# Eight instead of twelve query groups in two passes, in a fused attention and ternary MLP kernel on eight cores

## The chip, the cores and the metric

One Trainium2 chip, all 8 cores, one launch. Each core works on one of eight sequences (4096 tokens of 1024 features) with its own copy of all weights; the cores exchange nothing. The time is that of the slowest core, in device microseconds (us). Engines: TensorE (PE), VectorE (DVE), ScalarE (ACT), GpSimd (POOL) and SyncE (SP), which issues DMAs.

## The reference

Layer norm of x, then x + attention + MLP, on the same normalised input. The attention has 8 heads of 256, with keys and values made from a latent of 64 that all heads share, and no mask. The MLP has weights rounded to -1, 0 or 1 by their mean magnitude and activations rounded to 8 bits by each token's maximum.

```python
xn = layernorm(x)                              # x: (8, 4096, 1024)
q = (xn @ Wq.T).reshape(b, t, 8, 256)
kv_latent = xn @ Wkv_down.T                    # 64 wide
k = (kv_latent @ Wk_up.T).reshape(b, t, 8, 256)
v = (kv_latent @ Wv_up.T).reshape(b, t, 8, 256)
attn = softmax(einsum('bqhd,bkhd->bhqk', q, k) * 256 ** -0.5)
a = einsum('bhqk,bkhd->bqhd', attn, v).reshape(b, t, 2048) @ Wo.T
# bitlinear(x, w) = act_quant(x) @ weight_quant(w).T
#   weight_quant(w): s = 1 / mean|w|;       clip(round(w * s), -1, 1) / s
#   act_quant(x):    s = 127 / max|x| (row); clip(round(x * s), -128, 127) / s
m = bitlinear(silu(bitlinear(xn, w_gate)) * bitlinear(xn, w_up), w_down)
y = x + a + m
```

## The kernel before

The key projection is folded into the queries and the value projection into the output weight, so attention runs in the latent of 64: scores are products over 64 rows, and values are 64 wide with a column of ones for the softmax's sum. After a first part (norm, transposed tokens, latents, first queries: `PRO` steps) everything runs along one list of **positions** from `FIRST` = 64 on. Each engine's program is a loop over positions; at each it does, in a fixed order, what tables such as `ABS_ACT`, `TERN`, `WD_ROUND`, `UNIT` hold for that position. Semaphores tie the engines together, and each engine's order is fixed. A position has no set duration.

Along the positions run four things:

- **Two-pass groups** (`NW` of them, 64 positions each). A group is 512 queries of two heads. `pair` (L687) makes scores of 128 queries by 512 keys for two heads, VectorE takes the maxima (`pair_max`, L899), one every second position. `LAG` = 72 positions later TensorE makes the transposed scores with the maximum already subtracted (L823), ScalarE takes the exponential (L1223), one a position, and TensorE multiplies by the values (L836). Sums and reciprocals go through DMAs and end in GpSimd's `head_end` (L1361).
- **Units** (the other queries). A tile of 128 queries has 32 units (8 heads, 4 blocks of 1024 keys), a unit every second position from `LATE0` on: two score matmuls (L863), VectorE's negated maximum (`block_max`, L957), ScalarE's exponential (L1172). A DMA transpose from SyncE turns two units at once (`turn`, L555), and eight small matmuls (L849) multiply by the values some 13 positions later. GpSimd joins four units (`row_join`, L1377 on). The scores of pairs and of units share two pairs of PSUM banks, in turn.
- **The weights.** First magnitude sums, 96 loads of 512 KB (`ABS_LOAD`), two of three summed by ScalarE (L1127) and one by VectorE (L932). Then 32 slabs of gate and up weights of 1 MB (`SLAB_LOAD`, from GpSimd): GpSimd rounds two halves (L1326, L1328) and writes one (L1344), VectorE writes the other (`slab_out`, L939). Last 32 slabs of down weights of 512 KB (`WD_LOAD`, L531, from SyncE): GpSimd rounds (`down_round`), VectorE writes (`down_out`, L946). A load waits until its buffer, one of three, was written out.
- **The token loop** (`token_products`): per 128 tokens 64 products for gate (L764), 64 for up (L775), 8 for the attention's output (L790), 64 for down (L799), 6400 in all. `QUOTA` says how many are due by each position: none before `G0`, then 5980 evenly up to `END_A` less a pause of 12 positions, then 8 a position. The first gate's tanh waits for all the weights.

The count of due products grows so:

```python
per = QUOTA_A / (END_A - G0 - PAUSE)
elif g >= G0:
    if 128 <= done and paused < PAUSE: paused += 1
    else: done += per
```

With `NW` = 12, `LATE0` is 842, `G0` 844 and `END_A` 2143. On SyncE and on VectorE the orders at one position are: SyncE: `q_load`, `abs_load`, `wd_load`, the sums' DMAs, `qd_load`, `turn`, `x_turn`, `h_turn`. VectorE: `block_max`, `row_least`, `row_inverse`, `pair_max`, the weights' steps, then the token loop's. GpSimd takes the weights first and the rows of units after them.

Of the kernel before, what the change touches and what calls it, by code (L numbers as in the profile page):

```python
# [48 lines left out]

LAG = 72  # L50
FIRST = 64
NW = 12
NT2 = 2 * NW
LATE0 = 64 * NW + LAG + 2
NU = 32 * (NTC - NW)
NROW = NU // 4
PV_LAG = 13
G0 = LATE0 + 2
END_A = LATE0 + 2 * NU + PV_LAG + 8
PAUSE = 12  # L60
QUOTA_A = 5980
# [11 lines left out]
def ffn_quota():  # L73

    done, g, out = 0.0, 0, []
    per = QUOTA_A / (END_A - G0 - PAUSE)
    paused = 0
    while done < 6400:
        if g >= END_A:
            done += TAIL  # L80
        elif g >= G0:
            if 128 <= done and paused < PAUSE:
# [38 lines left out]
def by_position(pairs):  # L121
    out = {}
    for g, e in pairs:
        out.setdefault(g, []).append(e)
    return out
# [19 lines left out]
MISC_G += [(Q_AT[i], ("q",) + Q_JOBS[i]) for i in range(30)]  # L145
MISC_G += [(160 + 2 * i, ("mc", i)) for i in range(8)]
MISC_G += [(64 * (n + 1) + 3, ("bias", n)) for n in range(NW)]
MEAN_G = (277, 508, 740)
MISC_G += [(MEAN_G[s], ("mean", s)) for s in range(3)]
MISC = by_position(MISC_G)  # L150


def abs_at(j):
    if j < 32:
        return 156 + (15 * j) // 4
    return 277 + (73 * (j - 32)) // 10 if j < 64 else 508 + (73 * (j - 64)) // 10


SLAB_G = [283 + (146 * s) // 10 if s < 16 else 516 + (146 * (s - 16)) // 10 for s in range(32)]

SLABS = [(s, half, c) for s in range(2) for half in range(2) for c in range(8)]


def wd_tern_at(i):
    return 746 + (28 * i) // 10

# [3 lines left out]
ABS_LOAD = by_position((FIRST if j < 3 else max(FIRST, abs_at(j - 3) + 1), j) for j in range(96))  # L172
WD_ROUND = by_position((wd_tern_at(i), i) for i in range(32))
WD_OUT = by_position((wd_tern_at(i) + 3, i) for i in range(32))
WD_LOAD = by_position((742 + 2 * i if i < 3 else wd_tern_at(i - 3) + 4, i) for i in range(32))
TERN = by_position((SLAB_G[i] + 3 * (1 - k), (i, k)) for i in range(32) for k in (1, 0))
TERN_OUT = by_position((SLAB_G[i] + 4, i) for i in range(32))
SLAB_LOAD = by_position((200 + i if i < 2 else SLAB_G[i - 2] + 8, i) for i in range(32))
WO_LOAD = by_position((94 + 7 * i, i) for i in range(8))
Q_LOAD = by_position((64 * n - 46, n) for n in range(3, NW))  # L180
Q_STORE = by_position((Q_AT[i] + 3, i) for i in range(30))
# [61 lines left out]
def build(known):  # L243
# [20 lines left out]
    q_d = dram("q_d", [512, T])  # L264
    u_d = dram("u_d", [512, NW * 128])
    u2_d = dram("u2_d", [T, 512])
# [3 lines left out]
    with contextlib.ExitStack() as ctx:  # L270
# [604 lines left out]
        def vector_program(ve):  # L875
# [173 lines left out]
            for g in range(FIRST, POS):  # L1049
# [8 lines left out]
                for s in range(3):  # L1058
                    if g == MEAN_G[s] - 2:
                        weights_sum(s)  # L1060
# [477 lines left out]
```

## Time and profile before

| | |
|---|---|
| median of 3 runs | 2862.06 us (2852.98 to 2927.17) |
| profiled execution, its own time | 2849.48 us |
| its span on the slowest core (4) | 2847.9 us |
| spans of the eight cores | 2819.2 to 2847.9 us |
| busy: TensorE, VectorE, ScalarE, GpSimd | 88%, 73%, 59%, 33% |
| DMA moved | 412.67 MB, 145 GB/s |

The span runs from the first to the last instruction of one core. Busy shares are means over the span. TensorE's matmuls overlap in their recorded times, so a group's sum can exceed its share. All rows are of core 4. Since the positions are passed in order by every engine, the count of an operation that comes once in so many positions tells how many positions a stretch of time holds.

### The profile page before, as it was taken

How to read it: one execution, taken by the hardware profiler on the slowest of the kernel's cores; microseconds unless marked ns; L12 is line 12 of the kernel's file. 1: busy time of each engine (PE TensorE's matmuls, PEld its weight loads, DVE VectorE, ACT ScalarE, POOL GpSimd, SP SyncE). 2: the span in 40 equal slices, each digit the busy share in tenths (PEclk: the TensorE clock that was granted, in tenths of full speed). 3: DMA queues.
4: the chain of work that ended last, by engine and by line, in shares of the span. 5: the costliest groups of instructions: out<-in, count | busy, mean ns of one | idle time of the engine just before them, and what ended most of it. 6: DMA issues, size and time to landing. Idle time of an engine off the chain costs nothing.

```text
span 2847.9 us, 54496 instructions; the slowest of 8 cores (2819.2 to 2847.9 us)
## 1 busy us (share of the span) xinstructions
PE 2506.8 (88%) x15822; PEld 1070.3 (38%) x15942; DVE 2065.4 (73%) x2864; ACT 1670.9 (59%) x2453; POOL 941.6 (33%) x1313
## 2 busy tenths in 40 slices
PE   4698888988838999999999889999998999999998
PEld 2233222222213444444444444444444444444443
DVE  6755899888547777777777777777777777777753
ACT  4366888788725556555555555555555565555531
POOL 6211067666762223222222222222222222222220
PEclk9699999899969999999999999999999999999999
DMA  9444777666558777887777677777786777787732
GB/s 234 104 74 109 206 185 211 189 192 182 149 140 133 137 138 132 142 144 151 149 142 139 131 132 144 139 146 151 140 151 130 141 140 138 146 151 151 136 80 71
DMA packets 933950, 412.67 MB, mean 145 GB/s; under 512 B 887680, under 2 KB 888832, under 8 KB 929568
## 3 DMA queue, kind: packets, MB, share of 16 engines
q1 hardware_dynamic: 901168, 306.53, 56.4%
q0 software_dynamic: 32496, 102.64, 13.2%
q8 instruction: 141, 2.31, 0.3%
q14 instruction: 145, 1.19, 0.1%
HBM read 180.52 MB, written 24.82 MB: 72 GB/s over the span
## 4 chain that ended last, share of the span: by engine, by line
PE 48%; DVE 19%; issue 16%; ACT 8%; DMA 4%; POOL 4%; DVEq 1%; ACTq 0%; SPq 0%; POOLq 0%; another core or an unknown queue 0%
PE psF L799 12%; PE psF L764 8%; PE psF L775 8%; DVE smf L957 7%; PE psF L863 4%; PE psF L823 4%; DVE smf L899 3%; PE psF L849 3%; PE psF L836 3%; ACT stg L1199 2%; PE psF L687 2%; PE psF L662 2%; ACT ptb L1172 2%; DVE stg L1011 2%; ACT stg L1205 2%
## 5 line engine op out<-in xcount | busy, mean ns | idle before, releaser
L1172 ACT ACTIVATE ptb<-psF,smf 128x1024 bf16<-128x1024 f32 x640 | 710.5, 1112 | 755.3 <-DVE smf L957 750.6
L957 DVE TENSOR_REDUCE smf<-psF 128x1 f32<-128x1024 f32 x640 | 778.9, 1218 | 174.4 <-PE psF L863 172.8
L775 PE MATMUL psF<-w,xr 128*128 128x512 fp8e4 x2048 | 532.5, 382 | 25.4 <-DVE stg L1000 24.9
L899 DVE TENSOR_REDUCE smf<-psF 128x2 f32<-128x1024 f32 x384 | 457.4, 1219 | 122.0 <-PE psF L687 117.7
L799 PE MATMUL psF<-w,stg 128*128 128x512 fp8e4 x1984 | 505.5, 390 | 33.1 <-DVE stg L1000 32.8
L764 PE MATMUL psF<-w,xr 128*128 128x512 fp8e4 x2048 | 533.2, 382 | 0.0
L1223 ACT ACTIVATE ptb<-psF 128x512 bf16<-128x512 f32 x768 | 418.1, 606 | 131.7 <-PE psF L823 122.1
L1377 POOL TENSOR_TENSOR osb<-osb,smf 128x260 f32<-128x260 f32 x160 | 98.9, 618 | 728.8 <-ACT osb L1186 725.5
L1000 DVE SCALAR_TENSOR_TENSOR stg<-stg,psF 128x512 f32<-128x512 f32 x256 | 175.3, 685 | 220.4 <-ACT stg L1199 219.4
L823 PE MATMUL psF<-tb,lat_b 65*128 65x512 bf16 (+1 forms) x747 | 294.6, 398 | 44.6 <-ACT ptb L1223 42.4
L863 PE MATMUL psF<-lat_b,qd_b 64*128 64x512 bf16 x1280 | 253.4, 391 | 61.8 <-ACT ptb L1172 53.0
L849 PEld LDWEIGHTS psF<-latv_b,tb 128*128 128x128 bf16 x5120 | 244.5, 99 | 154.7 <-issue 8.7
L836 PE MATMUL psF<-ptb,latv_b 128*128 128x512 bf16 x743 | 282.8, 395 | 10.7 <-ACT ptb L1223 6.2
L775 PEld LDWEIGHTS psF<-w,xr 128*128 128x128 bf16 x2048 | 177.7, 98 | 247.9 <-issue 86.3
L799 PEld LDWEIGHTS psF<-w,stg 128*128 128x128 bf16 x1984 | 173.5, 99 | 258.9 <-issue 106.5
L849 PE MATMUL psF<-latv_b,tb 128*128 128x65 bf16 x5120 | 262.8, 194 | 4.2 <-DVE stg L1011 2.8
L764 PEld LDWEIGHTS psF<-w,xr 128*128 128x128 bf16 x2048 | 179.6, 98 | 218.4 <-issue 51.5
L1405 POOL TENSOR_SCALAR stg<-stg 128x1024 bf16<-128x1024 f32 x128 | 134.0, 1047 | 241.7 <-ACT stg L1205 232.6
L687 PE MATMUL psF<-lat_b,tb 64*128 64x512 bf16 x768 | 156.8, 405 | 56.9 <-DVE smf L899 45.7
L1199 ACT ACTIVATE stg<-psF,smf 128x512 f32<-128x512 f32 x256 | 174.2, 680 | 51.5 <-PE psF L764 51.5
L1205 ACT ACTIVATE stg<-stg,smf 128x1024 f32<-128x1024 f32 x128 | 142.1, 1140 | 75.4 <-DVE smf L1033 75.4
L1011 DVE TENSOR_TENSOR stg<-psF,stg 128x512 f32<-128x512 f32 x256 | 175.1, 684 | 7.7 <-PE psF L775 3.6
(109 smaller groups left out, 2183.1 us busy)
## 6 DMA issues: line engine op xcount, KB each, us to landing
stg<-WdT SPq DMA_DIRECT2D x64, 512.0 KB, 4.8
xr<-x POOLq DMA_DIRECT2D x33, 512.0 KB, 4.6
stg<-x SPq DMA_DIRECT2D x32, 512.0 KB, 7.1
stg<-WgT SPq DMA_DIRECT2D x32, 512.0 KB, 5.2
stg<-WgT POOLq DMA_DIRECT2D x16, 1024.0 KB, 7.8
stg<-WuT SPq DMA_DIRECT2D x32, 512.0 KB, 5.3
stg<-WuT POOLq DMA_DIRECT2D x16, 1024.0 KB, 6.9
stg<-x POOLq DMA_DIRECT2D x31, 512.0 KB, 6.2
```

The costliest lines, as they stand in the source:

```text
L764: m = pe.matmul(fbank(gate_use(u)), xqT[tc % 2][:, dc * 128:(dc + 1) * 128], wg8[:, dc * NI + isl * 512: dc * NI + (isl + 1) * 512], start ...
L775: m = pe.matmul(fbank(up_use(u)), xqT[tc % 2][:, dc * 128:(dc + 1) * 128], wu8[:, dc * NI + isl * 512: dc * NI + (isl + 1) * 512], start=( ...
L799: m = pe.matmul(fbank(down_use(t, n)), src[:, ic * 128:(ic + 1) * 128], wd8[:, ic * D + n * 512: ic * D + (n + 1) * 512], start=(ic == 0), ...
L823: pe.matmul(bank(s2_bank(g2)), latE[half][0:rows, kt * 128:(kt + 1) * 128], qe(n, half)[0:rows, :], start=True, stop=True).then_inc(*p_s2. ...
L836: pe.matmul(bank(6), latv(hu % 2, kt), pT[(32 * hu + kt) % 12], start=(kt == 0), stop=(kt == 31)).then_inc(*p_pv.up((hu, kt)))
L849: m = pe.matmul(bank(6)[:, (v % 4) * 65:(v % 4 + 1) * 65], pt[(v // 2) % 3][:, o:o + 128], latV[:, (v % 4) * 8 + i, LR:2 * LR + 1], start= ...
L863: m = pe.matmul(bank(b + part), qd[(v // 8) % 2][r:r + LR, h * 128:(h + 1) * 128], latE[part][r:r + LR, k:k + 512], start=True, stop=True)
L899: ve.tensor_reduce(mx[n % 2].rearrange("pp (x c) -> pp c x", c=8)[:, c, j * 2: j * 2 + 2], bank(slot_bank["s1", k1], 2).rearrange("pp (h k ...
L957: ve.tensor_reduce(negu[:, v % 32:v % 32 + 1], bank(slot_bank["unit", v], 2), axis=AX.X, op=ALU.max, negate=True).then_inc(*v_unit.up(v))
L1011: ve.tensor_tensor(h32[:, isl * 512:(isl + 1) * 512], fbank(up_use(u)), th[u % 2], op=ALU.mult).then_inc(*v_mul.up(u))
L1172: ac.activation(pr[r % 3][:, o:o + 1024], bank(slot_bank["unit", v], 2), AF.Exp, bias=negu[:, v % 32:v % 32 + 1]).then_inc(*a_unit.up(v))
L1223: ac.activation(pT[g2 % 12], bank(s2_bank(g2)), AF.Exp).then_inc(*a_exp.up(g2))
```

## The change

`NW` goes from 12 to 8. So 8 groups (the first 1024 tokens) go the two-pass way, and 24 tiles of 32 units the other; `LATE0` becomes 586 and `END_A` stays 2143. `G0` becomes `LATE0 + 128` = 714. The tables of the weights' positions change: magnitudes from 72 and one every 5.75 positions later on, slabs from 186 and one every 11.5, down slabs from 558 and one every 4.5. Nothing else is edited.

```diff
-NW = 12
+NW = 8
...
-G0 = LATE0 + 2
+G0 = LATE0 + 128
...
-MEAN_G = (277, 508, 740)
+MEAN_G = (180, 366, 552)
...
 def abs_at(j):
     if j < 32:
-        return 156 + (15 * j) // 4
-    return 277 + (73 * (j - 32)) // 10 if j < 64 else 508 + (73 * (j - 64)) // 10
+        return 72 + (32 * j) // 10
+    return 178 + (575 * (j - 32)) // 100 if j < 64 else 364 + (575 * (j - 64)) // 100
...
-SLAB_G = [283 + (146 * s) // 10 if s < 16 else 516 + (146 * (s - 16)) // 10 for s in range(32)]
+SLAB_G = [186 + (115 * s) // 10 if s < 16 else 372 + (115 * (s - 16)) // 10 for s in range(32)]
...
 def wd_tern_at(i):
-    return 746 + (28 * i) // 10
+    return 558 + (45 * i) // 10
...
-WD_LOAD = by_position((742 + 2 * i if i < 3 else wd_tern_at(i - 3) + 4, i) for i in range(32))
+WD_LOAD = by_position((552 + 2 * i if i < 3 else wd_tern_at(i - 3) + 4, i) for i in range(32))
...
-SLAB_LOAD = by_position((200 + i if i < 2 else SLAB_G[i - 2] + 8, i) for i in range(32))
+SLAB_LOAD = by_position((168 + i if i < 2 else SLAB_G[i - 2] + 8, i) for i in range(32))
```

SyncE's queue, before, where the last loads of down weights (L531) end and the first transposes of units (L555) begin; L567, L572 and L579 are the sums of a two-pass half group on their way, L542 the queries of a tile's head pair, L586 the transpose of x:

```order
L579 DMA tb<-rec_d 64x512
L531 DMA stg<-WdT 128x1024 x4
L586 DMA_TRANSPOSE xr<-xr 128x8x128
L542 DMA qd_b<-q_d 64x2x128 x2
L567 DMA smf<-tb 128x1x4
L542 DMA qd_b<-q_d 64x2x128 x2
L572 DMA rec_d<-smf 128x4
L555 DMA_TRANSPOSE tb<-ptb 128x16x128
L579 DMA tb<-rec_d 64x512
L555 DMA_TRANSPOSE tb<-ptb 128x16x128 x3
```

The same place of the changed kernel, from the first transpose on:

```order
L555 DMA_TRANSPOSE tb<-ptb 128x16x128
L531 DMA stg<-WdT 128x1024
L579 DMA tb<-rec_d 64x512
L555 DMA_TRANSPOSE tb<-ptb 128x16x128
L531 DMA stg<-WdT 128x1024
L555 DMA_TRANSPOSE tb<-ptb 128x16x128
L531 DMA stg<-WdT 128x1024
L555 DMA_TRANSPOSE tb<-ptb 128x16x128
L542 DMA qd_b<-q_d 64x2x128 x2
L531 DMA stg<-WdT 128x1024
```

Before, no load of weights stood behind a transpose; now one stands between nearly every two of them.

TensorE, before, from the last two-pass matmuls into the first units:

```order
L836 MATMUL psF<-ptb,latv_b 128x512 x3
L863 MATMUL psF<-lat_b,qd_b 128x512 x2
L764 MATMUL psF<-w,xr 128x512 x2
L863 MATMUL psF<-lat_b,qd_b 128x512 x2
L764 MATMUL psF<-w,xr 128x512 x6
L775 MATMUL psF<-w,xr 128x512 x3
```

TensorE of the changed kernel, the same place:

```order
L836 MATMUL psF<-ptb,latv_b 128x512 x3
L863 MATMUL psF<-lat_b,qd_b 128x512 x16
L849 MATMUL psF<-latv_b,tb 128x65 x16
L863 MATMUL psF<-lat_b,qd_b 128x512 x2
L849 MATMUL psF<-latv_b,tb 128x65 x16
L863 MATMUL psF<-lat_b,qd_b 128x512 x6
```

The gate products (L764) that stood between the first units are gone from here; they come in 64 units later.

VectorE of the changed kernel, where the units' maxima (L957) begin:

```order
L946 TENSOR_SCALAR w<-stg 128x1024 x6
L957 TENSOR_REDUCE smf<-psF 128x1
L946 TENSOR_SCALAR w<-stg 128x1024
L957 TENSOR_REDUCE smf<-psF 128x1
L953 RECIPROCAL smf<-smf 128x4
L957 TENSOR_REDUCE smf<-psF 128x1
```

Before, all 32 of the down weights' writes (L946) stood ahead of the first L957; now 6 do, and 26 lie among the first 64 units.

## Rows read from the trace of the kernel before

**Rows 1.** The page, part 1: busy time and share of the span by engine.

```profile
PE 2506.8 (88%) x15822; PEld 1070.3 (38%) x15942; DVE 2065.4 (73%) x2864; ACT 1670.9 (59%) x2453; POOL 941.6 (33%) x1313
```

**Rows 2.** Table by stage: length; busy PE, PEld, DVE, ACT, POOL; clock; DMA share; GB/s.

```profile
127.00:286.00 159.00, 144.93 (x706) 52.94 (x718) 82.13 (x72) 98.46 (x185) 25.48 (x40) 0.95 0.40 85
286.00:535.00 249.00, 218.52 (x989) 69.98 (x1008) 225.15 (x216) 217.02 (x417) 130.16 (x115) 0.99 0.76 202
...
786.00:834.00 48.00, 11.88 (x34) 3.78 (x35) 13.13 (x25) 8.66 (x15) 39.30 (x31) 0.57 0.53 153
834.00:2724.00 1890.00, 1735.21 (x12148) 787.07 (x12204) 1413.44 (x2090) 1070.28 (x1343) 491.22 (x898) 0.98 0.75 140
2724.00:2847.00 123.00, 114.89 (x583) 52.80 (x585) 48.64 (x80) 25.83 (x33) 21.78 (x31) 0.99 0.31 74
```

**Rows 3.** Stretches, the two-pass maxima (L899) alone: length, busy, count.

```profile
127.00:286.00 159.00, 78.06 (x64) 0.95 0.40 85
286.00:535.00 249.00, 189.52 (x161) 0.99 0.76 202
```

**Rows 4.** The same of the units' maxima (L957).

```profile
834.00:2724.00 1890.00, 777.39 (x639) 0.98 0.75 140
```

**Rows 5.** Waits, 780 to 834 us: us in total, times, longest.

```profile
DVE w L946 <- POOL stg L1328: 41.4, 15, 4.9
...
PE psF L823 <- ACT ptb L1223: 36.3, 1, 36.3
```

**Rows 6.** Timeline, 1500 to 1512 us: start, duration, what.

```profile
1499.83 0.39 PE L764 MATMUL psF<-w,xr 128*128 128x512 fp8e4 x1
...
1510.06 2.12 PE L799 MATMUL psF<-w,stg 128*128 128x512 fp8e4 x9
```

**Rows 7.** Table of stretches, 400 to 500 us; columns as in rows 2.

```profile
400.00:500.00 100.00, 89.74 (x413) 29.04 (x421) 93.88 (x90) 87.94 (x169) 72.95 (x64) 1.00 0.77 206
```

**Rows 8.** Groups by line, 400 to 500 us: busy, mean ns, idle before.

```profile
L939 DVE TENSOR_SCALAR w<-stg 128x1024 fp8e4<-128x1024 f32 x10 | 9.9, 990 | 1.4 <-POOL stg L1328 1.4
L932 DVE TENSOR_REDUCE smf<-stg 128x1 f32<-128x1024 f32 x6 | 7.3, 1209 | 0.0
...
L1223 ACT ACTIVATE ptb<-psF 128x512 bf16<-128x512 f32 x136 | 73.4, 603 | 12.0 <-PE psF L823 10.7 <-remote 0.3
L1127 ACT ACTIVATE stg<-stg 128x1024 f32<-128x1024 f32 x13 | 13.7, 1052 | 0.0
...
L1326 POOL TENSOR_SCALAR stg<-stg,smf 128x1024 f32<-128x1024 f32 x19 | 22.0, 1156 | 2.6 <-POOL stg L1328 1.8 <-POOL tb L1361 0.4
L1328 POOL TENSOR_SCALAR stg<-stg 128x1024 f32<-128x1024 f32 x19 | 20.3, 1068 | 3.4 <-POOL stg L1326 3.4
L1344 POOL TENSOR_TENSOR w<-stg,smf 128x1024 fp8e4<-128x1024 f32 x10 | 19.9, 1993 | 1.5
L1361 POOL TENSOR_TENSOR tb<-tb 64x512 bf16<-64x512 f32 x5 | 6.5, 1301 | 17.8 <-DMA tb<-rec_d 17.6
```

**Rows 9.** DMA view, 1200 to 2400 us: queue totals; issues to landing in us.

```profile
q1 hardware_dynamic: 540896, 136.03, 66.3%
...
tb<-ptb SPq DMA_TRANSPOSE x203, 4.5
```

**Rows 10.** DMA view, 480 to 530 us: packets, MB, share of 16 engines.

```profile
q1 hardware_dynamic: 2189, 5.10, 39.1%
q0 software_dynamic: 740, 5.27, 34.3%
```

**Rows 11.** The page's costliest groups: busy, mean ns, idle before, releaser.

```profile
L1172 ACT ACTIVATE ptb<-psF,smf 128x1024 bf16<-128x1024 f32 x640 | 710.5, 1112 | 755.3 <-DVE smf L957 750.6
...
L863 PE MATMUL psF<-lat_b,qd_b 64*128 64x512 bf16 x1280 | 253.4, 391 | 61.8 <-ACT ptb L1172 53.0
```

**Rows 12.** Groups by line, 786 to 834 us, VectorE: the down weights' writes.

```profile
L946 DVE TENSOR_SCALAR w<-stg 128x1024 fp8e4<-128x1024 f32 x14 | 10.4, 742 | 36.8 <-POOL stg L1328 36.8
```

**Rows 13.** Table of stretches, 900 to 920 us; columns as in rows 2.

```profile
900.00:920.00 20.00, 18.03 (x126) 8.08 (x124) 14.36 (x20) 9.23 (x14) 5.28 (x10) 1.00 0.93 156
```

## Prediction, made before the changed kernel ran

> **What bounds the kernel now.** I read the profile from the stages inwards, because the share of busy time is a mean over stages with different limits: TensorE shows 88% busy over the span, VectorE 73%, GpSimd 33% [rows 1]. The table by stage comes next [rows 2]. Its borders are the times at which the row maxima of VectorE reach certain positions: position 64 at 127 us, 192 at 286, 512 at 535, 842 at 834 and the last unit (2120) at 2724. In it the reader is to see three regimes. From 286 to 535 us, in the two-pass attention, TensorE, VectorE and ScalarE are all 87 to 90% busy. From 786 to 834 us TensorE works 11.88 us of 48. From 834 us to the end of the attention it works 1735 us of 1890, and no other engine comes near. Then 123 us of token products alone.
>
> The counts of the maxima turn time into positions [rows 3, 4]: a maximum in the two-pass part stands for two positions, so 127 to 286 us is 64 maxima or 1.24 us a position, and 286 to 535 is 161 maxima or 0.773. In the last part a unit is two positions: 639 units in 1890 us is 2.957 us a unit, 1.478 a position.
>
> Why is TensorE idle before 834? The waits of 780 to 834 us say it [rows 5]: VectorE waited 41.4 us for GpSimd's rounding of the down weights (L1328), and TensorE stood once for 36.3 us. That wait is put down to ScalarE's exponential, but VectorE, which does the maximum of the first unit, is the engine behind it: its program has `down_out` ahead of `block_max`. So about 48 us are lost because the 32 slabs of `Wd` end after the two-pass attention.
>
> Why 1.478 us a position later? The products follow each other every (2.12 - 0.39)/8 = 0.216 us, from one row of nine [rows 6]. Today 5980 products are spread over 2143 - 844 - 12 = 1287 positions, 4.647 each. So a unit carries 9.29 products, 2.01 us, and its own two score matmuls and eight value matmuls. TensorE's order is full; it, not a wait, sets the pace.
>
> **The change, part by part.** A group and a tile take 64 positions each, and 12 + 20 is 8 + 24, so `END_A` stays at 2143. Four groups leave the two-pass way and four tiles of 32 units are added. What moves is where position 842 (now 586) lies, where the products start (844, now 714) and how dense the weights are.
>
> *Positions 64 to 192.* Magnitude sums now begin at 72, not 156, about 25 more of them here, 17 on ScalarE at 1.05 us and 8 on VectorE at 1.21 us [rows 8]. The two engines work 98 and 82 us of these 159, TensorE 145 [rows 2], so nearly all of it lies beside TensorE's work. I take 4 us, bounds 0 and 15 (what is hidden is 28 us of engine time, half of which would show if the cover went). Position 192 at 290 us.
>
> *Positions 192 to 512.* A slab comes every 11.5 positions instead of 14.6, a magnitude every 5.75 instead of 7.3. In 400 to 500 us, 136 exponentials are 136 positions, with VectorE busy 93.9, ScalarE 87.9, GpSimd 73.0 us, DMA 0.77 [rows 7, 8]. The denser rate adds per 136 positions 2.5 slabs and 5.1 magnitudes. VectorE: 2.5 x 0.99 + 1.7 x 1.21 = 4.5 us, to 98.4. ScalarE: 3.4 x 1.05 = 3.6, to 91.5. GpSimd: a slab is 2 x (1.156 + 1.068) + 1.993 = 6.44 us, so 2.5 of them are 16, to 89; it also waits 17.6 us there for the spread reciprocals (L1361), and its program cannot go around that wait. 89 + 17.6 = 107 us for 136 positions is 0.78 a position, against 0.735 now. If GpSimd's wait shrinks as GpSimd itself gets late, nothing is lost; if not, 320 x 0.05 = 16 us. I take 16, because `slab_out` stands in VectorE's order ahead of the next maximum; bounds 0 and 50. The upper one is what 320 positions cost more if they run at 0.93, a third of the way from 0.773 to the 1.24 of the first part. Position 512 at 535 + 4 + 16 = 555 us.
>
> *Positions 512 to 586.* No more maxima, only exponentials at 73.4/136 = 0.54 us [rows 8]: 74 of them are 40 us, and GpSimd's last three slabs and seven down rounds are worth 5 more. Position 586 at 600 us.
>
> *Positions 586 to 714: the new stage,* 64 units with no products and 26 of the 32 down slabs beside them. The idle 48 us are gone, since units now run while weights are made. What bounds it must be bounded from rows of other stages. VectorE: 64 x 1.217 + 26 x 0.742 = 97 us [rows 4, 12]. GpSimd: 26 x 2.2 and the row joins, under 100. From the DMA side: in 1200 to 2400 us queue 1 was busy 66.3% for 136.03 MB, 796 us, nearly all transposes, so one transpose of a pair of units (0.524 MB) holds the 16 engines 3.07 us [rows 9]. A plain 512 KB load, from 10.37 MB in 73.4% of 50 us, holds them 1.86 us [rows 10]. The stage needs 29 transposes landed and 23 loads of `Wd`: 29 x 3.07 + 23 x 1.86 + some 4 for queries and x = 136 us. The fullest 20 us that I found show a share of 0.93 [rows 13], so 136/0.93 = 146 us, 2.3 us a unit. I take 146; below stands 100 (VectorE), above 189 (today's unit with products). In SyncE's order each load now stands between two transposes, and a load waits for `down_out` of three slabs before: a late GpSimd thus holds the transposes, the value matmuls behind them, and so the units. Position 714 at 746 us.
>
> *Positions 714 to 2121.* 5980/(2143 - 714 - 12) = 4.220 products a position, 0.427 fewer, worth 0.427 x 0.216 = 0.092 us. So 1.386 instead of 1.478: 1407 x 1.386 = 1950 us. VectorE works 1413 us of 1890 now, 2.21 a unit [rows 2]; it then needs 1.22 + 0.99 x 4.220/4.647 = 2.12 of the new 2.77, so TensorE stays the bound. The DMA share of 0.75 goes to 0.80 at most (0.75 x 2.957/2.77).
>
> *The rest* keeps its 124 us. Sum: 746 + 1950 + 124 = **2820 us** of span against 2848, 1.0% less. Balance: 48 us of idle and four groups' work saved before, 64 units' own work carried in the open, 20 us given to denser weights. The profiled execution took 2849.5 us, 13 below the median 2862; I add about half of that and forecast **2828 us**.
>
> One rule of the Trainium skill would move the stage at 586. Its page Advanced Engine Details and Errata, section X-Bar Transpose (TRN2), says that transposing DMAs run as fast as regular ones. The trace disagrees, 3.07 against 1.86 us for equal bytes [rows 9, 10]. By that rule the stage's DMA would be about 100 us and VectorE its bound.
>
> **The rivals.**
> *A: the stage at 586 is not bound by DMA.* With transposes at 1.86 us the need is 29 x 1.86 + 43 + 4 = 101 us. Units then go by VectorE (1.52 with its share of the weights) or by the two pairs of score banks, (0.39 + 1.22 + 1.11)/2 = 1.36 us [rows 11] with value matmuls in between: I take 1.75 a unit, 112 us, 34 less than forecast: 2794. With the denser weights before it hidden as well, 20 us more: 2774. For it: a transpose lands after 4.5 us [rows 9], and the order leaves eight positions. Against: the 3.07 us. Chance 0.21.
> *B: the weights crowd out the attention.* GpSimd's waits stretch 192 to 512 to its upper bound and the new stage to 165 us: + 34 + 19, so 2881. For it: GpSimd waits in every window; a late slab stops VectorE. Against: VectorE waited only 1.4 us for it in 400 to 500 us (the row of L939) [rows 8]. Chance 0.14.
> *C, the other side: fewer products do not shorten a position.* If units are set by the ring of banks, transposes and ScalarE and not by TensorE's order, 1407 positions keep 1.478 us: + 130, so 2958, slower. It equals today's median at 1.410 us a position and is 2% slower from 1.451 on. For it: ScalarE waits 750.6 us for the maxima, so each unit's chain is tight [rows 11]. Against: TensorE is busy 92% there [rows 2]. Chance 0.12.
>
> **How the numbers follow.** The forecast has 0.53, A 0.21, B 0.14, C 0.12. The range leaves out C and the fastest part of A: 2780 to 2886. A measurement of this kernel tells apart about 2%, that is below 2805 and above 2919. Faster is most of A and a little of the forecast, 0.21; slower is most of C, 0.11; the same 0.68.
>
> **What would show it.** TensorE idle before the first product shrinks from 48 us to little. First unit near 600 us, first gate product near 746, DMA share near 0.9 between. 2.77 us a unit after that. Magnitudes ahead of 192 cost nothing visible. Wrong if the new stage takes under 120 or over 175 us, or if units later need 2.85 us or more.

## The result and the profile after

The changed kernel takes 2914.52 us as a median of 4 runs (2907.8 to 2955.23), the one before 2860.78. The ratio is 1.0189, 95% interval 1.0154 to 1.0225: it is slower by about 1.9%, where I had forecast 1.2% less, and 2914.5 us lies above my range of 2780 to 2886. The interval leaves no doubt that it is slower, but not that it is slower by the 2% that I had set as what can be told apart. (Single runs of either kernel in which one die ran at a lower clock are left out of the ratio.)

The profiled execution has a span of 2911.3 us on core 4. The page's busy row, beside [rows 1]:

```profile
PE 2458.6 (84%) x16317; PEld 1077.0 (37%) x16422; DVE 2079.4 (71%) x2916; ACT 1685.9 (58%) x2373; POOL 982.4 (34%) x1429
```

TensorE does 48 us less than before and is busy for a smaller share. The table by stage, with columns as in [rows 2]; the borders are now positions 64, 192, 510 (the last two-pass maximum), 586 (the first unit), 714 (the first products), 2120 (the last unit) and the end:

```profile
131.00:305.00 174.00, 146.70 (x716) 54.16 (x730) 92.44 (x87) 117.99 (x223) 28.93 (x44) 0.96 0.70 168
305.00:585.00 280.00, 235.01 (x973) 71.04 (x993) 232.78 (x222) 215.82 (x409) 212.97 (x184) 0.89 0.79 213
585.00:647.00 62.00, 40.66 (x156) 15.26 (x157) 12.37 (x21) 43.21 (x86) 48.20 (x40) 0.85 0.54 162
647.00:800.00 153.00, 66.99 (x595) 34.66 (x594) 102.37 (x131) 79.09 (x94) 87.73 (x113) 0.51 0.95 200
800.00:2788.00 1988.00, 1791.41 (x12850) 814.65 (x12906) 1500.07 (x2187) 1152.08 (x1444) 521.63 (x968) 0.98 0.75 142
2788.00:2911.00 123.00, 112.98 (x574) 51.93 (x576) 48.41 (x79) 23.70 (x31) 20.21 (x29) 0.98 0.32 75
```

The fourth row is the new stage. TensorE is busy 67 of 153 us, the granted clock is 0.51, which is its lower level of 1.2 GHz (at 2.4 GHz it reads 1), and the DMA engines are at 0.95. In the second row GpSimd is busy 76%, against 52% in [rows 2].

The units' maxima alone, the counterpart of [rows 4], for the last 1988 us of the attention:

```profile
800.00:2788.00 1988.00, 855.76 (x703) 0.98 0.75 142
```

That is 2.828 us a unit or 1.414 a position, against 1.478 before and 1.386 forecast.

Core 4, stage by stage, in us. The last two columns are means over the eight cores, from the start times of the same maxima on each:

| positions (after) | forecast | core 4 | mean after | mean before |
|---|---|---|---|---|
| 64 to 192 | 163 | 173 | 173.5 | 157.0 |
| 192 to 510 | 263 | 281 | 274.5 | 251.2 |
| 510 to 586 | 47 | 62 | 65.3 | |
| 586 to 714 | 146 | 153 | 149.6 | |
| 714 to 2120 | 1949 | 1988 | 1987.5 | |
| 2120 to the end | 124 | 123 | 123.3 | 123.3 |

The forecasts of 263 and 47 are my 265 and 45 with the border at 510. The misses on core 4 are 10, 18, 15, 7 and 39 us, and the last of them is the largest. Core 4 also reaches position 64 at 131 us instead of 127; the means of the cores there are 128 and 129, so that is scatter.

Where TensorE waits in the long stage is in the stretch 1200 to 2400 us of core 4: first the row of the stretch, with columns as in [rows 2], then waits as engine and line, releaser, us in total, times, longest. Before:

```profile
1200.00:2400.00 1200.00, 1110.16 (x7793) 503.64 (x7829) 895.97 (x1323) 679.37 (x854) 313.22 (x576) 0.98 0.76 142
PE psF L790 <- DVE stg L1011: 27.3, 16, 2.4
PE psF L863 <- ACT ptb L1172: 25.6, 36, 2.1
PE psF L799 <- DVE stg L1000: 24.0, 16, 2.9
```

After:

```profile
1200.00:2400.00 1200.00, 1091.08 (x7817) 496.35 (x7850) 905.91 (x1323) 696.06 (x872) 314.48 (x584) 0.98 0.76 144
PE psF L863 <- ACT ptb L1172: 74.2, 84, 3.5
PE psF L799 <- DVE stg L1000: 25.4, 18, 2.6
```

TensorE is idle 109 of these 1200 us instead of 90. The scores of a unit (L863) wait three times as long for the exponential that frees their banks, while the wait of the attention's output (L790) is gone.

### The profile page after: what moved, and what is told of

The parts are those of the page before. It is cut to its first block, busy times and chain, and to the rows that moved or that the text cites. A ratio compares the mean times of both kernels' runs of the same rounds, so it can differ in the third digit from the quotient of the medians.

```text
span 2911.3 us, 55355 instructions; the slowest of 8 cores (2893.9 to 2911.3 us)
## 1 busy us (share of the span) xinstructions
PE 2458.6 (84%) x16317; PEld 1077.0 (37%) x16422; DVE 2079.4 (71%) x2916; ACT 1685.9 (58%) x2373; POOL 982.4 (34%) x1429
## 3 DMA queue, kind: packets, MB, share of 16 engines
q1 hardware_dynamic: 1037488, 340.06, 61.1%
## 4 chain that ended last, share of the span: by engine, by line
PE 44%; DVE 17%; issue 16%; ACT 8%; DMA 7%; POOL 3%; SPq 3%; DVEq 1%; ACTq 0%; another core or an unknown queue 0%; POOLq 0%
PE psF L799 11%; PE psF L764 8%; PE psF L775 8%; DVE smf L957 7%; PE psF L863 5%; PE psF L849 3%; ACT ptb L1172 3%; DVE stg L1011 2%; PE psF L823 2%; SPq L555 2%; ACT stg L1205 2%; ACT stg L1199 2%; PE psF L836 2%; PE psF L662 2%; DMA tb<-rec_d 1%
## 5 line engine op out<-in xcount | busy, mean ns | idle before, releaser
L1172 ACT ACTIVATE ptb<-psF,smf 128x1024 bf16<-128x1024 f32 x768 | 852.8, 1113 | 866.7 <-DVE smf L957 831.0
L957 DVE TENSOR_REDUCE smf<-psF 128x1 f32<-128x1024 f32 x768 | 934.9, 1219 | 225.2 <-PE psF L863 222.9
L764 PE MATMUL psF<-w,xr 128*128 128x512 fp8e4 x2048 | 538.0, 382 | 1.3 <-DVE stg L1011 1.2
L863 PE MATMUL psF<-lat_b,qd_b 64*128 64x512 bf16 x1536 | 315.3, 407 | 197.7 <-ACT ptb L1172 184.2
L899 DVE TENSOR_REDUCE smf<-psF 128x2 f32<-128x1024 f32 x256 | 305.1, 1220 | 109.2 <-PE psF L687 107.7
L849 PEld LDWEIGHTS psF<-latv_b,tb 128*128 128x128 bf16 x6144 | 298.2, 101 | 226.6 <-issue 67.6
L849 PE MATMUL psF<-latv_b,tb 128*128 128x65 bf16 x6144 | 323.2, 198 | 41.9 <-DMA tb<-ptb 41.3
L1223 ACT ACTIVATE ptb<-psF 128x512 bf16<-128x512 f32 x512 | 281.2, 605 | 114.1 <-PE psF L823 103.0
L764 PEld LDWEIGHTS psF<-w,xr 128*128 128x128 bf16 x2048 | 176.7, 98 | 215.8 <-issue 57.0
L863 PEld LDWEIGHTS psF<-lat_b,qd_b 64*128 64x128 bf16 x1536 | 80.5, 93 | 391.4 <-issue 373.6
L823 PE MATMUL psF<-tb,lat_b 65*128 65x512 bf16 (+1 forms) x497 | 202.1, 410 | 6.4 <-ACT ptb L1223 5.3
L836 PE MATMUL psF<-ptb,latv_b 128*128 128x512 bf16 x495 | 193.9, 407 | 6.2 <-ACT ptb L1223 3.9
```

What stands on the lines that cost most here:

```text
L764: m = pe.matmul(fbank(gate_use(u)), xqT[tc % 2][:, dc * 128:(dc + 1) * 128], wg8[:, dc * NI + isl * 512: dc * NI + (isl + 1) * 512], start ...
L823: pe.matmul(bank(s2_bank(g2)), latE[half][0:rows, kt * 128:(kt + 1) * 128], qe(n, half)[0:rows, :], start=True, stop=True).then_inc(*p_s2. ...
L836: pe.matmul(bank(6), latv(hu % 2, kt), pT[(32 * hu + kt) % 12], start=(kt == 0), stop=(kt == 31)).then_inc(*p_pv.up((hu, kt)))
L849: m = pe.matmul(bank(6)[:, (v % 4) * 65:(v % 4 + 1) * 65], pt[(v // 2) % 3][:, o:o + 128], latV[:, (v % 4) * 8 + i, LR:2 * LR + 1], start= ...
L863: m = pe.matmul(bank(b + part), qd[(v // 8) % 2][r:r + LR, h * 128:(h + 1) * 128], latE[part][r:r + LR, k:k + 512], start=True, stop=True)
L899: ve.tensor_reduce(mx[n % 2].rearrange("pp (x c) -> pp c x", c=8)[:, c, j * 2: j * 2 + 2], bank(slot_bank["s1", k1], 2).rearrange("pp (h k ...
```

## The experiments

Every time below that is called a mean is over the eight cores. Between positions 970 and 2120 all kernels run units and products only, so "a position" below is the mean over these 1150 positions unless another border is named; it is 1.482 us in the kernel before and 1.408 in the changed one. Three more kernels with the code of before in this stretch give 1.482 to 1.483, four more with that of the changed kernel 1.406 to 1.410. Each mean is from one execution.

### What a lighter position costs

The kernel before with the changed kernel's products per position:

```diff
-QUOTA_A = 5980
+QUOTA_A = 5431
```

> The kernel before with QUOTA_A 5431 instead of 5980: 4.220 products a position instead of 4.647 up to position 2143, the other 549 added to the tail of 8 a position. All else is as before, so this is the changed kernel's later rate alone. Theory 1 (TensorE's order sets the pace, 0.216 us a product): positions 842 to 2120 take 1.386 us each, 1771 us instead of 1890, as the prediction had it. Theory 2 (part of the pace is the ring of score banks, so a lighter position is not shorter by the full price): 1.41 to 1.42 us each, as in the changed kernel, 1802 to 1815 us, and TensorE waits more for ScalarE's exponential of the units (L863) than the 53 us of before. Either way the 549 products come back in the tail, at 0.22 to 0.29 us each.

2887 us, beside 2851 for the kernel before on the same chip. Units of core 4, 995 us to 2613 us:

```profile
995.00:2613.00 1618.00, 699.59 (x576) 0.99 0.78 144
```

576 units in 1618 us are 1.405 us a position; the mean of the cores is 1.407, that of the changed kernel 1.408. Positions 842 to 2120 took 1801 us. So the rate of the changed kernel's long stage follows from its 4.220 products alone, and theory 2 holds. TensorE waits for the exponential as in the changed kernel:

```profile
PE psF L863 <- ACT ptb L1172: 80.1, 79, 3.3
PE psF L799 <- DVE stg L1000: 24.7, 18, 2.6
```

Here it helps to split a position into TensorE's busy and idle time, as means over the cores from 970 to 2120. In the kernel before they are 1.376 and 0.106 us, in this run 1.276 and 0.131, in the changed kernel 1.278 and 0.130. TensorE's own time fell by 0.10 us, no less than 0.427 products at my 0.216 us (0.092). But 0.025 us of idle time came in beside it, and that is what was missing from the forecast.

The 549 products took 90 us out of the positions (0.165 each) and put 131 us into the tail (0.238 each). This shows that moving products from the positions into the tail is a loss by itself.

### More products a position

The changed kernel with a fuller quota:

```diff
-QUOTA_A = 5980
+QUOTA_A = 6300
```

> The changed kernel with QUOTA_A 6300 instead of 5980: 4.446 products a position from 714 on, and 100 instead of 420 in the tail of 8 a position. By the slope between the kernel before and the first experiment (0.165 us a product) a position takes 1.413 + 0.226 x 0.165 = 1.450 us and 1406 of them 52 us more; the tail of 123 us falls by 320 x 0.24 to 0.29 = 77 to 93 us. The span falls by 25 to 40 us. If TensorE's own 0.216 us a product rules, the gain is 8 to 24 us.

2880.7 us; the mean span falls from 2902 to 2874. 714 to 2120 took 41 us more (2028), the tail 64 less (58.9). A product more costs (1.442 - 1.408)/0.226 = 0.15 us in a position and 0.20 in the tail. The span is in the expected band, both parts are smaller than I wrote. The idle time of a position falls back from 0.130 to 0.108 us: the added products go in part where TensorE had waited.

### The exponential, the maximum, and both, halved

These cut the ring that a unit's banks go round: scores, maximum, exponential, next scores. The first run:

```diff
-ac.activation(pr[r % 3][:, o:o + 1024], bank(slot_bank["unit", v], 2), AF.Exp,
+ac.activation(pr[r % 3][:, o:o + 512], bank(slot_bank["unit", v], 1), AF.Exp,
```

> The changed kernel with the units' exponential over 512 of 1024 keys (the other half of each row keeps stale values): 1.11 us becomes about 0.6, which shortens only the ring maximum, exponential, freed bank, next scores. TensorE's work is the same. Theory ring (TensorE waits for the exponential, and that wait, 74 us of 1200, is what keeps the later positions at 1.414 us instead of the 1.386 of its own work): 714 to 2120 takes 1.38 to 1.39 us a position, about 1945 us instead of 1988, and TensorE's wait before L863 falls below 30 us of 1200. Rival (VectorE, whose bursts of token work delay the maximum): 1.40 or more. The stage 586 to 714 is bound by DMA and stays at 145 to 153 us.

The run takes 2833 us. 714 to 2120 fell from 1988 to 1921 us, more than expected, and the wait before L863 to 42.1 us of 1200, less than expected. The cause was in the ring or in ScalarE's queue, but not only there. The same cut in the kernel before:

> The kernel before with the units' exponential over 512 of 1024 keys (stale values in the other half). It asks whether the ring of score banks already cost something at 4.647 products a position, where I took TensorE's order as full at 1.478 us. If it was full: 842 to 2120 stays within 10 us of 1891. If the ring was in the pace there too, as in the changed kernel, where the same cut took 1988 to 1921 us: 1840 to 1870 us.

The run takes 2794 us. 842 to 2120 fell from 1891 to 1825 us, further than either of my bands. So the position was not full in the kernel before either: 66 us of it hung on the exponential's length. Waits of core 4, 1200 to 2400 us:

```profile
PE psF L790 <- DVE stg L1011: 23.3, 18, 2.8
PE psF L799 <- DVE stg L1000: 19.8, 15, 2.5
PE psF L863 <- ACT ptb L1172: 14.5, 19, 1.7
```

With the exponential short, what remains are waits for VectorE. Therefore the maximum next:

```diff
-ve.tensor_reduce(negu[:, v % 32:v % 32 + 1], bank(slot_bank["unit", v], 2), axis=AX.X, op=ALU.max,
+ve.tensor_reduce(negu[:, v % 32:v % 32 + 1], bank(slot_bank["unit", v], 1), axis=AX.X, op=ALU.max,
```

> The changed kernel with the units' maximum over 512 of 1024 keys (so the softmax is shifted by another value and may be off): 1.22 us becomes about 0.7. Theory VectorE (its queue is what TensorE's waits grow from): 842 to 2120 falls by more than the exponential's cut gave (1.411 to 1.366 us a position), to 1.34 to 1.35. If the ring's length alone counts, the same 0.5 us less gives the same 1.36 to 1.37.

> The kernel before with the same cut. Theory VectorE: 842 to 2120 at 1.42 to 1.43 us a position or less, and the difference to the run before is then near 0.216 x 0.427 = 0.092. If the slope is not VectorE's: the difference stays at 0.06 to 0.07.

And both cuts in either kernel:

> The changed kernel with maximum and exponential over 512 of 1024 keys. The ring of score banks is then about 1.1 us shorter for each unit, and VectorE and ScalarE lighter. TensorE should be 96% busy or more, and a position should take what its order takes: 4.220 x 0.216 + (0.32 + 0.5)/2 = 1.32 us, 1.33 with the clock's dips.

> The kernel before with the same two cuts. If a product's own price is 0.216 us when nothing else is in the way, 4.647 products give 1.41 to 1.42 us, 0.092 more than in the run before this one. If the difference stays at 0.06 to 0.07, the low price of a product is TensorE's own (its order hides part of the other matmuls), and my 0.216 was wrong as a marginal price from the start.

These four take 2768, 2739, 2733 and 2704 us, in the order of their expectations.

| us a position, 970 to 2120 | before (4.647) | after (4.220) | difference | per product |
|---|---|---|---|---|
| as they are | 1.482 | 1.408 | 0.074 | 0.17 |
| exponential halved | 1.431 | 1.363 | 0.068 | 0.16 |
| maximum halved | 1.396 | 1.312 | 0.084 | 0.20 |
| both halved | 1.367 | 1.287 | 0.080 | 0.19 |

TensorE's part of these positions, busy and idle us as means over the cores, with the granted clock:

| | before: busy, idle, clock | after: busy, idle, clock |
|---|---|---|
| as they are | 1.376, 0.106, 0.981 | 1.278, 0.130, 0.987 |
| exponential halved | 1.357, 0.075, 0.993 | 1.272, 0.091, 0.989 |
| maximum halved | 1.348, 0.047, 0.998 | 1.258, 0.054, 0.996 |
| both halved | 1.345, 0.022, 0.999 | 1.255, 0.032, 0.997 |

The maximum's 0.5 us are worth 0.09 us a position, the exponential's 0.05. That fits VectorE, with 1.22 us a unit and the token loop's work in the same order, as the heavier link, and with the maximum halved the two kernels differ by 0.084 us, nearer to the 0.092 that I had for that theory than to 0.06 to 0.07. Both together give 0.12. Most of this is idle time; the rest is busy time that shrinks at equal work, while the clock goes from 0.98 to 1.00. The levels of the last four runs are 0.03 to 0.05 below what I had written. TensorE is then almost always busy; the stretch 1200 to 2400 us of core 4, the kernel before with both halved and the changed one with both halved:

```profile
1200.00:2400.00 1200.00, 1181.58 (x8486) 542.61 (x8485) 750.39 (x1443) 565.53 (x927) 340.32 (x623) 1.00 0.83 153
```

```profile
1200.00:2400.00 1200.00, 1173.34 (x8621) 538.65 (x8620) 751.98 (x1447) 575.09 (x957) 343.40 (x641) 1.00 0.87 159
```

At 98% busy 0.427 products are worth 0.080 us, 0.19 each. Neither of the two ways that I wrote for the last run came out: 0.080 lies between 0.06 to 0.07 and 0.092. The second table shows why. TensorE's busy time differs by 0.090 us, 0.21 a product, close to my 0.216; even here 0.010 us of idle time comes back as positions get lighter. In the kernels as they are it is 0.024. So 0.216 was about right as TensorE's own price, and the shortfall is waiting.

### The magnitudes ahead of 192

```diff
-        return 156 + (15 * j) // 4
+        return 72 + (32 * j) // 10
```

> The kernel before with one part of the change: the first 32 magnitudes at 72 + 3.2j instead of 156 + 3.75j. It tells what the 15 us between positions 64 and 192 of the changed kernel are (159 us before, 174 after). If the magnitudes cost them: 170 to 174 us here too. If they are the first slab, whose rounding on GpSimd stands at position 186 and waits for the last query product at 191, it stays at 159 to 163 us here, since the slabs are at their old places.

The run takes 2853 us. Positions 64 to 192 took 169.0 us as a mean, against 157.0. The magnitudes thus cost 12 of the changed kernel's 16.5 us. Its first slab is left for the other 4.5: GpSimd waits there 6.4 us for the last query product, but the slab was not moved alone. In this run the 12 us come back, since 192 to 510 takes 239.3 us instead of 251.2 (251 to 258 in five kernels with the old weights): the magnitudes are gone from there. In the changed kernel others have taken their place. The chip ran core 4 so:

```profile
132.00:302.00 170.00, 144.54 (x708) 53.31 (x721) 89.66 (x80) 114.31 (x216) 25.44 (x40) 0.96 0.61 151
```

TensorE's work is the 144.9 us of [rows 2], in 170 us instead of 159. The cover that I had counted on was not there. Its waits for ScalarE's copies of the queries (L1140) ahead of the pairs' scores (L687) grow most; before, 127 to 286 us:

```profile
PE psF L687 <- ACT qd_b L1140: 2.4, 3, 1.2
```

With the early magnitudes, 132 to 302 us:

```profile
PE psF L687 <- ACT qd_b L1140: 5.1, 6, 2.2
PE psF L687 <- ACT osb L1140: 4.9, 4, 2.0
```

ScalarE and VectorE have room, but the order is fixed: a copy that TensorE needs soon comes out late when magnitudes stand before it.

### The weights' density alone

The kernel before with `NW` = 12 and `G0` = `LATE0` + 2, and with all the changed positions of the weights; against the changed kernel:

```diff
-NW = 8
+NW = 12
...
-G0 = LATE0 + 128
+G0 = LATE0 + 2
```

> The kernel before (twelve groups, products from position 844) with all of the changed kernel's weight positions. It takes crowding alone. Theory crowding: positions 192 to 512 take 275 to 285 us as in the changed kernel (249 before), and 512 to 586 are slow too. Rival (the changed kernel's loss there comes from something else in it): 249 to 260 us. The weights end at position 700, long before 842, so the 48 us in which TensorE waited before the first product should be gone: position 842 at 800 to 815 us instead of 834, and the span 15 to 35 us below that of before if the crowding costs 30 us.

2831.6 us beside 2850.6 for the kernel before on that chip. 192 to 510 took 264.1 us as a mean, so my band of 275 to 285 was too high. The changed kernel and six variants with its code up to position 510 took 266 to 275 us, 270 as their mean; the kernel before and four variants with its code there took 251 to 258, 254 as their mean. The scatter of this stage is thus some 4 us to either side, and the denser weights cost 16 us in the changed kernel and 10 in this run. On the cores of the kernel before this stage takes 241 us at a granted clock of 1.00 and up to 268 us at 0.87, and the kernels with the dense weights show mean clocks of 0.92 to 0.94 there, against 0.95 to 0.97 with the old ones. So part of the 16 us goes with the lower clock; whether that is a cause or a result of TensorE's waits no run here shows. 510 to 586 says nothing here, since maxima go on. The idle time before the first product is gone. Core 4, 764 us (position 766) to 809 (842):

```profile
764.00:809.00 45.00, 41.35 (x160) 15.34 (x163) 5.35 (x15) 41.56 (x81) 7.73 (x8) 0.92 0.17 44
```

TensorE is busy 41 of 45 us, where it took 84 us as a mean before. Position 842 comes at 809 us on core 4 instead of 834.

### GpSimd or the loads between 192 and 510

GpSimd's second step on a slab cut short:

```diff
-return gp.tensor_scalar(w, w, CM + 1.0, CM - 1.0, op0=ALU.min, op1=ALU.max)
+wc = w if name[0] == "wd" else w[:, 0:64]
+return gp.tensor_scalar(wc, wc, CM + 1.0, CM - 1.0, op0=ALU.min, op1=ALU.max)
```

> The changed kernel with GpSimd's clipping (L1328) of the gate and up slabs cut from 1024 to 64 columns, so most gate and up weights are left unclipped: GpSimd's work on a slab falls by two clips, about 2.0 us of 6.4, and DMAs stay. Theory GpSimd (its lateness stops VectorE in the two-pass part and delays the end of the slabs): positions 192 to 512 fall from a mean over the cores of 275 us to about 258, and 512 to 586 from 65 us to 45 to 50. Theory DMA or ScalarE (loads, or the denser magnitudes): both stay within 5 us.

And the slab loads cut short:

```diff
-gp.dma_start(out=wsb[i % 2], in_=src[c * 128:(c + 1) * 128, half * 2048:(half + 1) * 2048])
+gp.dma_start(out=wsb[i % 2][:, 0:128], in_=src[c * 128:(c + 1) * 128, half * 2048:half * 2048 + 128])
```

> The changed kernel with each slab load of gate and up weights cut from 2048 to 128 columns, so the rest of these weights is rounded from what the buffer held. It takes 32 x 3.2 = about 100 us of DMA time out of positions 168 to 544 and leaves GpSimd's work as it is. Theory DMA: 192 to 512 falls from 275 us to about 255. Theory GpSimd: it stays within 6 us of 275, and 512 to 586 near 62.

192 to 510 took 259.3 us with the lighter GpSimd and 256.9 with the small loads, against the 270 of the seven kernels with that code. Each gives 11 to 14 us, as each theory had expected for its own run, so neither alone is the cause. VectorE's wait for GpSimd's rounding ahead of `slab_out` on core 4, in the changed kernel (305 to 585 us), with the lighter GpSimd (298 to 563; the line of the rounding is L1329 there) and with the small loads (298 to 558):

```profile
DVE w L939 <- POOL stg L1328: 19.9, 6, 7.3
```

```profile
DVE w L939 <- POOL stg L1329: 6.7, 2, 4.0
```

```profile
DVE w L939 <- POOL stg L1328: 18.0, 14, 3.3
```

In the kernel before it was 2.9 us (286 to 533 us). So a late GpSimd held VectorE, and the lighter one mostly ended that. The small loads left that wait nearly as it was, and in the changed kernel GpSimd waited only 0.4 us for a slab's load. How the loads cost time here stays open. 510 to 586 stayed at 61.1 and 58.8 us, near the 62 to 65 of the changed kernel and its variants with full loads. That stage has another cause.

### The 15 us before the first unit

SyncE's timeline in the changed kernel, start, duration, what, around the end of the two-pass exponentials (634.9 us):

```profile
629.54 13.00 SPq L531 DMA_DIRECT2D stg<-WdT  x4
642.70 1.29 SPq L542 DMA_DIRECT2D qd_b<-q_d  x2
```

The queries of the first unit (L542) are issued only after four loads of down weights (L531), each of which waits for a buffer. And TensorE waits for them, in the waits of 585 to 647 us:

```profile
DVE w L946 <- POOL stg L1328: 18.7, 6, 6.0
...
PE psF L863 <- DMA qd_b<-q_d: 10.8, 1, 10.8
```

```diff
 def wd_tern_at(i):
-    return 558 + (45 * i) // 10
+    return 590 + (36 * i) // 10
```

> The changed kernel with the down slabs rounded at 590 + 3.6i instead of 558 + 4.5i, so that no round stands before the first unit (586). In the changed kernel positions 510 to 586 take 65 us as a mean over the cores (I had 45), and the exponentials end some 13 us before the first unit's scores: SyncE holds the first unit's queries behind four loads of down weights, which wait for buffers that GpSimd frees every 3 us. Theory: 510 to 586 falls to 48 to 54 us, and 586 to 714 grows, since 32 instead of 26 slabs lie in it: 150 to 162 us. Rival (the exponentials and what feeds them are slow by themselves): 510 to 586 stays at 60 us or more.

510 to 586 fell from 65.3 to 49.8 us as a mean, 586 to 714 rose from 149.6 to 157.2. The theory holds: with no down slab ahead of the first unit the 15 us are gone. What is shown is the pair of waits together, SyncE's on the buffers and VectorE's on GpSimd; they were not taken apart. Since the later stage got longer, 8 us of the 15 remain won, and the run takes 2906 us. Core 4, the two stages:

```profile
573.00:621.00 48.00, 40.12 (x159) 14.88 (x157) 7.86 (x15) 42.94 (x85) 35.54 (x30) 0.93 0.48 151
621.00:776.00 155.00, 67.75 (x594) 34.84 (x595) 105.08 (x137) 78.48 (x95) 100.39 (x121) 0.51 0.98 215
```

### What bounds the new stage

```diff
-sp.dma_start(out=wsa[i % 3], in_=wdT_d[i * 128:(i + 1) * 128, :])
+sp.dma_start(out=wsa[i % 3][:, 0:64], in_=wdT_d[i * 128:(i + 1) * 128, 0:64])
```

> The changed kernel with each load of down weights cut from 1024 to 64 columns, so the rest of the down weights is rounded from what the buffer held: that part of the result is left out. It takes 23 x 1.86 = 43 us of DMA time out of positions 586 to 714 and leaves every wait in place. Theory DMA (the stage runs at a share of 0.95): the stage falls from 153 us to 110 to 120. Theory chain (the ring of two pairs of banks at TensorE's half clock, or SyncE's order): it stays above 140 us and the share falls to 0.7.

The run takes 2886 us. 586 to 714 fell from 149.6 to 131.5 us as a mean, on each core alone (130 to 134 against 146 to 153). The row of core 4:

```profile
639.00:769.00 130.00, 66.58 (x592) 34.44 (x592) 101.17 (x130) 78.16 (x94) 90.41 (x113) 0.52 0.80 144
```

So DMA was the bound, and two fifths of the 43 us that I took away came back as time. That is less than my band of 110 to 120 us, since another wait takes over. TensorE's waits on core 4 in the changed kernel, 647 to 800 us:

```profile
PE psF L863 <- ACT ptb L1172: 44.2, 33, 3.2
PE psF L849 <- DMA tb<-ptb: 40.4, 18, 8.0
```

With the small loads, 639 to 769 us:

```profile
PE psF L863 <- ACT ptb L1172: 58.3, 49, 3.8
PE psF L849 <- DMA tb<-ptb: 4.5, 2, 4.0
```

The wait for the transposes is nearly gone, and the one for the exponential is left, with the clock still at 0.52. Late buffers were not behind it: in the changed kernel SyncE waited for `down_out` only once in this stage, for 1.6 us. 2.05 us a unit is then, by these waits, the pace of the ring at the lower clock; no run shortened both. With the halved exponential or maximum and full loads (above) the stage stayed at 146 and 144 us, which fits a bound by DMA.

### The weights 44 positions sooner, twelve groups

The weights 44 positions sooner in the kernel before, at their old spacing:

```diff
-MEAN_G = (277, 508, 740)
+MEAN_G = (233, 464, 697)
...
-        return 156 + (15 * j) // 4
-    return 277 + (73 * (j - 32)) // 10 if j < 64 else 508 + (73 * (j - 64)) // 10
+        return 112 + (15 * j) // 4
+    return 233 + (73 * (j - 32)) // 10 if j < 64 else 464 + (73 * (j - 64)) // 10
...
-SLAB_G = [283 + (146 * s) // 10 if s < 16 else 516 + (146 * (s - 16)) // 10 for s in range(32)]
+SLAB_G = [239 + (146 * s) // 10 if s < 16 else 472 + (146 * (s - 16)) // 10 for s in range(32)]
...
-    return 746 + (28 * i) // 10
+    return 703 + (41 * i) // 10
...
-WD_LOAD = by_position((742 + 2 * i if i < 3 else wd_tern_at(i - 3) + 4, i) for i in range(32))
+WD_LOAD = by_position((698 + 2 * i if i < 3 else wd_tern_at(i - 3) + 4, i) for i in range(32))
```

> The kernel before, with the weights' positions moved 44 sooner at their old spacing (magnitudes from 112, slabs from 239) and the down slabs at 703 + 4.1i instead of 746 + 2.8i, so that they end at 830 in a stretch where the attention still runs. Twelve groups, products from 844. If TensorE's 48 idle us before the first product are the only thing lost there, position 842 comes at 785 to 795 us instead of 834 and the ratio is 0.983 to 0.988. If GpSimd then stands in the way of the two-pass attention as it does with the dense weights, 0.99 to 1.00.

Ratio 0.991 to the kernel before (0.9883 to 0.9938), outside the 0.983 to 0.988 that I had for the idle time alone. 766 to 842 fell from 84.4 to 61.3 us as a mean, not to about 40. The 7 us that the sooner magnitudes cost in 64 to 192 came back in 192 to 510. So half of the idle time was won. The other half is the same wait: TensorE still stands once for 19.5 us on core 4, where it stood 36.3 in [rows 5], and VectorE waits 45 us for GpSimd's rounding of the down weights ahead of the first unit.

The same with a fuller quota:

```diff
-QUOTA_A = 5980
+QUOTA_A = 6240
```

> The kernel with the weights 44 positions sooner (twelve groups) and QUOTA_A 6240: 4.848 products a position instead of 4.647, and 160 instead of 420 in the tail. If a product more costs 0.165 us up here too, the 1278 positions to 2120 take 1278 x 0.202 x 0.165 = 43 us more, and the tail 62 to 75 less: the ratio to the kernel before falls from 0.991 to 0.980 to 0.984. If TensorE's order is full at 4.647 (0.216 or more a product), 56 us more: 0.984 to 0.991.

2814.85 us, ratio 0.9842 (0.9788 to 0.9896): the fastest of the kernels that leave nothing out; by the two ratios 3.4% below the changed kernel. A position takes 1.508 us, 0.13 us for each product added, which is less than its own 0.21, and the tail 54 us less. The low price is not waiting that was filled: idle time stayed at 0.104 us a position, against 0.107 with the weights alone. But the granted clock was 0.992 in place of 0.980. Why it was higher was not tried.

## Why the prediction was wrong

**Right.** The idle time before the first product ends with the weights; in the run with dense weights and twelve groups 766 to 842 takes 43 us instead of 84. (Of the 48 us that the prediction calls idle, TensorE worked 12.) In 192 to 510 I took 16 us for the density and bounds of 0 to 50; the means of the kernels with the new and the old weights are 270 and 254. For the new stage I took 146 us from the transposes' 3.07 and the loads' 1.86 us; it took 150 as a mean, at a DMA share of 0.95, and fell when the loads went. The Trainium skill (Advanced Engine Details and Errata, section X-Bar Transpose (TRN2)) has transposing DMAs as fast as regular ones. By that rule the stage's DMA would have been 101 us, and the trace disagrees again: queue 1 was busy 93.1% of the stage for 29.64 MB.

```profile
q1 hardware_dynamic: 71344, 29.64, 93.1%
```

The plain loads among them are 12.1 MB, at 1.86 us per 0.524 MB 43 us; the other 99 us for 32 transposes would be 3.1 us each. Split by the size of its packets, the queue's packets of 256 B, nearly all of them of transposes, took 2.84 us per 0.524 MB, and those of 4 KB, nearly all of them of loads, 2.03. The tail was right.

**Wrong, first and most: "TensorE's order is full; it, not a wait, sets the pace."** I took the whole 0.216 us of a product off each position. Removed products gave back 0.17 us (0.165 in the run with the kernel before). TensorE's own time did fall by the full price, 0.098 us a position for 0.427 products (a little of it by the clock, 0.987 against 0.981), but its idle time grew from 0.106 to 0.130 us, so that a position fell by 0.075. With the first 128 positions, which take 1.443 us each both at 4.220 and at 4.446 products, that made 714 to 2120 39 us longer than forecast. The rival that fewer products do not shorten a position at all was not right either: they give back about four fifths. What I did not weigh was the idle part. TensorE was busy 1110 of 1200 us, and I never closed the sum of a unit: 2.01 us of products, and no figure for the scores and value matmuls in the other 0.95. The halved maximum and exponential show that 0.12 us a position, 8%, hung on that ring, in both kernels.

**Wrong, second: "64 to 192, I take 4 us".** It was 14 on core 4, just inside my bound of 15, and 16.5 as a mean. Engine time beside a busy TensorE is no cover where each step stands in the same order as those that TensorE waits for: the magnitudes' 28 us of engine time cost 12.

**Wrong, third: "512 to 586, ... worth 5 more".** Beyond the 42 us of exponentials that the forecast has from 510 to 586, it was 20 on core 4 and 23 as a mean. I had named SyncE's wait for `down_out` one stage later, where the transposes stand behind it, and missed the queries of the first unit, which stand behind four such loads at once.

These explain 39, 10 and 15 of the 91 us on core 4. Another 18 lie in 192 to 510. The density did not cause them, since it cost the 16 us that I had taken: core 4 stood 8 us under the mean of the kernels with the old weights in the trace that I read (clock 0.99), and 10 above that of the seven kernels with the new ones in this one (0.89). I had read one core of one execution as if it were the mean. And 7 lie in the new stage.

**And the whole.** The units' 64 positions without products run at 2.3 us a unit and with TensorE 44% busy. Before, it was 25% busy for 48 us there; now it is 44% busy for 153. The change traded a short deep gap for a long shallow one.

## What to carry to other kernels

A busy share of 92% is not a full engine: before giving a removed instruction its whole duration, look at what the engine still waits for, and expect the waits to take a part back (here 0.024 of 0.098 us a position). Work that goes into the shadow of a busy engine costs time when it stands in the same queues as what that engine waits for. Where a queue in fixed order carries both loads that wait for buffers and a load that starts the next stage, put the latter first.

## What was new about the hardware

The DMA engines ran at a share of 0.95 over 153 us and at 0.98 over 155 us with transposes and plain loads in one queue, above the 0.93 that I had as the fullest stretch. TensorE's granted clock was 0.51, the lower level, over a whole stage in which it was busy 44% in short pieces, and came back to 0.98 with the products.
